# First pair's bound computed among its own projections, first scores placed straight behind the last query projection, second pair's rotary rows by DMA, key maxima from the staged copy

### Which function is being tuned?

```python
def layer(x):                                   # x: (4, 4096, 2048) float32
    h = layernorm(x)
    q = ((h @ Wqa) @ Wqb), 16 heads of 128: 64 plain + 64 with rope
    c_kv, k_pe = split(h @ Wkva, [512, 64])     # k_pe (with rope) is shared by all heads
    k_nope, v = split(c_kv @ Wkvb per head, [64, 128])
    k = concat(k_nope, rope(k_pe))
    scores = causal(q @ k.T * 128 ** -0.5)
    x = x + (softmax(scores) @ v) @ Wo
    h = layernorm(x)                            # H = 8192
    return x + (silu(h @ w_gate.T) * (h @ w_up.T)) @ w_down.T
```

### What was edited?

- The key norms (8 matmuls of ones against squared rotary keys, each followed by a VectorE maximum) are made two at a time behind groups 3 to 6, not eight behind group 4. The keys and values of pair 0 begin behind group 7 and end behind group 31, not 5 to 28.
- The bound's event is the 20th among them (group 26), where the maxima that pair 0 needs are there; the ScalarE and VectorE parts of the bound follow at groups 28 and 29.
- The scores of units 0 and 1 come before the last query norm, and wait for what was read of their score banks only.
- The rotary rows of the second buffers `keven[1]` and `kodd[1]` are copied by two DMAs of the SyncE queue, not by VectorE.
- For pairs from 1 on, the largest key is found from the bf16 copy in `kst` and the bank is free once that copy is made.

```diff
@@ -73,6 +73,10 @@
                 units.append(dict(u=len(units), T=T, P=P, hh=hh, j=j, k=k, m=m, c=128 * r if r > 0 else 0,
                                   diag=r >= 0, first=k == 0, last=k == len(order) - 1))
     return units, jobs
+
+
+FIRST_SIDE = 7
+BOUND_AT = 19
 
 
 def side_schedule(units, jobs, NP, NK, NV):
@@ -94,7 +98,8 @@
             slots.setdefault(room[(n * len(room)) // len(parts)], []).append(part)
     for jb in jobs:
         slots.setdefault(jb["last"] + 2, []).append((("L", jb["T"], 0), 0))
-    events = [("K", 0, ks) for ks in range(NK)] + [("V", 0, kp) for kp in range(NV)] + [("B", 0, 0)]
+    events = [("K", 0, ks) for ks in range(NK)] + [("V", 0, kp) for kp in range(NV)]
+    events.insert(BOUND_AT, ("B", 0, 0))
     done_at = {}
     for s in sorted(slots):
         for ev, part in slots[s]:
@@ -595,10 +600,10 @@
             e.wait_ge(sEvA, na)
             e.wait_ge(sKrot, NB)
 
-            def key_norms():
+            def key_norms(k0):
                 e.wait_ge(sKpSq, 1)
                 e.wait_ge(sXcp, 2 * NT)
-                for k in range(NK):
+                for k in range(k0, k0 + 2):
                     if k >= 2:
                         e.wait_ge(sKpX, k - 1)
                     e.matmul(aux[k % 2][:, 0:512], ones_b[0:64, :], keven[0][0:64, k * 512:(k + 1) * 512],
@@ -618,8 +623,11 @@
                 kind, P, k = ev
                 a = aux[ev_index[ev] % 2]
                 n = ev_index[ev]
-                if part == 0 and n >= 2:
-                    e.wait_ge(evicted[events[n - 2][0]], kind_no[events[n - 2]])
+                before = events[n - 2] if n >= 2 else None
+                if part == 0 and n >= 2 and before[0] == "K" and before[1]:
+                    e.wait_ge(sKcp, NK * (before[1] - 1) + before[2] + 1)
+                elif part == 0 and n >= 2:
+                    e.wait_ge(evicted[before[0]], kind_no[before])
                 elif part == 0:
                     e.wait_ge(sKpX, NK)
                 if kind == "K":
@@ -657,7 +665,7 @@
                     for k in range(3):
                         if P:
                             e.wait_ge(sKst[k], 32 * len(range(k, NK * P, 3)))
-                    e.wait_ge(sKpF, 3)
+                    e.wait_ge(sKpF, 33 if P else 1)
                     e.wait_ge(sQh[P % 2], 96 * (P // 2 + 1))
                 if u >= 2:
                     e.wait_ge(sExp, u - 1)
@@ -708,20 +716,22 @@
                         mm.then_inc(done, 1)
                     if g >= 1:
                         query_norm(g - 1)
-                    if g == 4:
-                        key_norms()
+                    if FIRST_SIDE - NK // 2 <= g < FIRST_SIDE:
+                        key_norms(2 * (g - FIRST_SIDE + NK // 2))
+                    if g == FIRST_SIDE:
                         e.wait_ge(sWkvb, 16 * KVC)
-                    if 5 <= g < 5 + NK + NV:
-                        for part in range(2):
-                            side(events[g - 5], part)
+                    if FIRST_SIDE <= g:
+                        ev = events[g - FIRST_SIDE]
+                        for part in range(1 if ev[0] == "B" else 2):
+                            side(ev, part)
+            e.wait_ge(sDmask, 16)
+            for u in range(2):
+                e.wait_ge(sQcp, NJB * NP - 1 + u)
+                e.wait_ge(sSqA, NJB * NP - 1 + u)
+                e.wait_ge(sQmul, NJB * NP - 1 + u)
+                scores(units[u])
             query_norm(NJB * NP - 1)
-            side(events[NK + NV], 0)
-            e.wait_ge(sQcp, NJB * NP)
-            e.wait_ge(sQrope, NJB * NP)
             e.wait_ge(sQx, NJB * NP)
-            e.wait_ge(sDmask, 16)
-            scores(units[0])
-            scores(units[1])
             for s in range(NU + 2):
                 if s + 2 < NU:
                     scores(units[s + 2])
@@ -902,10 +912,12 @@
             e.wait_ge(sXtr, 2 * NT)
             e.tensor_copy(out=keven[0][64:128, :], in_=kodd[0][0:64, :]).then_inc(sKpF, 1)
 
-            def key_max():
-                for k in range(NK):
+            def key_max(k0):
+                for k in range(k0, k0 + 2):
                     e.wait_ge(sKpN, k + 1)
                     e.tensor_reduce(kpm[:, k:k + 1], aux[k % 2][:, 0:512], axis=AX.X, op=ALU.max).then_inc(sKpX, 1)
+                if k0 + 2 < NK:
+                    return
                 e.wait_ge(sKpX, NK)
                 e.tensor_reduce(kpm[:, 8:9], kpm[:, 0:NK], axis=AX.X, op=ALU.max).then_inc(sKp2, 1)
 
@@ -915,6 +927,20 @@
                 e.tensor_reduce(qm[:, col:col + 1], bank[g % 2][:, 0:512], axis=AX.X, op=ALU.max).then_inc(sQx, 1)
 
 
+
+            def key_range(ev, keys):
+                kind, P, k = ev
+                if P:
+                    e.wait_ge(sKcp, NK * (P - 1) + k + 1)
+                e.tensor_reduce(kab[:, (P % 2) * 8 + k:(P % 2) * 8 + k + 1], keys, axis=AX.X, op=ALU.max,
+                                apply_absolute_value=True).then_inc(sKev, 1)
+                if k == NK - 1:
+                    e.wait_ge(sKev, kind_no[ev])
+                    e.tensor_reduce(kmx[:, P % 2:P % 2 + 1], kab[:, (P % 2) * 8:(P % 2) * 8 + NK], axis=AX.X,
+                                    op=ALU.max).then_inc(sKmax, 1)
+                    e.wait_ge(sKmax, P + 1)
+                    e.tensor_tensor(out=ksq[:, P % 2:P % 2 + 1], in0=kmx[:, P % 2:P % 2 + 1],
+                                    in1=kmx[:, P % 2:P % 2 + 1], op=ALU.mult).then_inc(sKsq, 1)
 
             def evict(ev):
                 kind, P, k = ev
@@ -930,15 +956,7 @@
                         if n >= 3:
                             e.wait_ge(sKst[n % 3], 32 * (n // 3))
                         e.tensor_copy(out=kst[n % 3][:], in_=a[:, 0:512]).then_inc(sKcp, 1)
-                    e.tensor_reduce(kab[:, (P % 2) * 8 + k:(P % 2) * 8 + k + 1], a[:, 0:512], axis=AX.X, op=ALU.max,
-                                    apply_absolute_value=True).then_inc(sKev, 1)
-                    if k == NK - 1:
-                        e.wait_ge(sKev, kind_no[ev])
-                        e.tensor_reduce(kmx[:, P % 2:P % 2 + 1], kab[:, (P % 2) * 8:(P % 2) * 8 + NK], axis=AX.X,
-                                        op=ALU.max).then_inc(sKmax, 1)
-                        e.wait_ge(sKmax, P + 1)
-                        e.tensor_tensor(out=ksq[:, P % 2:P % 2 + 1], in0=kmx[:, P % 2:P % 2 + 1],
-                                        in1=kmx[:, P % 2:P % 2 + 1], op=ALU.mult).then_inc(sKsq, 1)
+                    key_range(ev, kst[n % 3][:] if P else a[:, 0:512])
                 elif kind == "V":
                     e.wait_ge(sVmm, kind_no[ev])
                     if P >= 2 and k == 0:
@@ -950,7 +968,7 @@
                     e.tensor_tensor(out=kb2[:, P % 2:P % 2 + 1], in0=a[:, 0:1], in1=kpm[:, 8:9],
                                     op=ALU.add).then_inc(sB2, 1)
                     e.wait_ge(sB2, P + 1)
-                    e.wait_ge(sQx, NJB * NP)
+                    e.wait_ge(sQx, NJB * NP if P else (NJB - 1) * NP + 1)
                     e.tensor_scalar(out=bnd[:, P * NJB:(P + 1) * NJB], in0=qm[:, P * NJB:(P + 1) * NJB],
                                     scalar1=kb2[:, P % 2:P % 2 + 1], scalar2=None, op0=ALU.mult).then_inc(sB3, 1)
 
@@ -1020,17 +1038,14 @@
                                     in1=rope2[:, o:o + 512], op=ALU.add).then_inc(sQrope, 1)
                     if g >= 1:
                         query_max(g - 1)
-                    if g == 4:
-                        key_max()
-                    if 6 <= g < 6 + NK + NV:
-                        evict(events[g - 6])
+                    if FIRST_SIDE - NK // 2 <= g < FIRST_SIDE:
+                        key_max(2 * (g - FIRST_SIDE + NK // 2))
+                    if FIRST_SIDE + 1 <= g:
+                        evict(events[g - FIRST_SIDE - 1])
+                    if g == FIRST_SIDE + BOUND_AT + 3:
+                        bound(0)
+            evict(events[NK + NV])
             query_max(NJB * NP - 1)
-            evict(events[NK + NV])
-            bound(0)
-            e.wait_ge(sQn, NJB * NP)
-            e.wait_ge(sKpF, 1)
-            e.tensor_copy(out=keven[1][64:128, :], in_=kodd[0][0:64, :]).then_inc(sKpF, 1)
-            e.tensor_copy(out=kodd[1][0:64, :], in_=kodd[0][0:64, :]).then_inc(sKpF, 1)
             for k in range(3):
                 e.wait_ge(sQsA[k], 16 * len(range(k, NJB * NP, 3)))
                 e.wait_ge(sQsB[k], 16 * len(range(k, NJB * NP, 3)))
@@ -1260,6 +1275,13 @@
                             in_=qlst[:, slot * 512:(slot + 1) * 512]).then_inc(sQlS[slot], 16)
                 qn += 1
 
+            def bound(P):
+                sl = slice(P * NJB, (P + 1) * NJB)
+                e.wait_ge(sB3, P + 1)
+                e.activation(out=bnd[:, sl], in_=bnd[:, sl], func=AF.Ln, bias=epsb[:, 0:1]).then_inc(sB4, 1)
+                e.wait_ge(sB4, 2 * P + 1)
```

(17 more changed lines are left out.)

### Where does the old version spend its time?

The page is one execution under the profiler, slowest core; times in us unless marked ns, Lnnn a source line. Parts: engine busy times, 40 slices in busy tenths (PEclk is TensorE's granted clock), DMA queues, the critical chain, the costliest instruction groups (busy, mean ns, idle before and its releaser), DMA issues.

```text
span 3965.4 us, 62096 instructions; the slowest of 8 cores (3945.6 to 3965.4 us)
## 1 busy us (share of the span) xinstructions
PE 3822.9 (96%) x19280; PEld 1812.3 (46%) x19280; DVE 2569.7 (65%) x4036; ACT 1295.1 (33%) x1746; POOL 1536.3 (39%) x962
## 2 busy tenths in 40 slices
PE   6998998999999899999999999999999999999998
PEld 3444354555555344444444444444444444444443
DVE  4324667777777544677777777777777766666665
ACT  3323116888889823222222222222222200000000
POOL 0000213444443400444444444444444376644660
PEclk9999999999999999999999999999999999999999
DMA  9364314766211655433333333333333377676665
GB/s 227 106 154 133 88 63 91 123 120 125 61 34 33 131 160 184 113 83 86 85 87 80 80 80 80 80 81 84 86 81 80 91 263 243 224 262 224 236 216 177
DMA packets 204267, 499.31 MB, mean 126 GB/s; under 512 B 46512, under 2 KB 139824, under 8 KB 164528
## 3 DMA queue, kind: packets, MB, share of 16 engines
q1 hardware_dynamic: 155744, 294.78, 22.6%
q0 software_dynamic: 23760, 160.70, 21.5%
q10 hardware_dynamic: 24448, 39.85, 3.2%
HBM read 499.74 MB, written 148.90 MB: 164 GB/s over the span
## 4 chain that ended last, share of the span: by engine, by line
PE 86%; DVE 4%; ACT 4%; issue 3%; DMA 3%; DVEq 0%; ACTq 0%; POOL 0%; SPq 0%; POOLq 0%
PE psW L773 19%; PE bank L773 15%; PE psW L839 10%; PE bank L839 7%; PE psW L590 6%; PE stg L773 5%; PE psW L706 4%; PE psW L744 4%; PE psW L670 4%; PE bank L687 3%; ACT pring L1294 3%; PE stg L839 2%; PE bank L744 2%; DMA kodd<-kst 1%; DMA xring<-x 1%
## 5 line engine op out<-in xcount | busy, mean ns | idle before, releaser
L1294 ACT ACTIVATE pring<-psW,bnd 128x1024 bf16<-128x1024 f32 (+3 forms) x640 | 603.3, 982 | 64.9 <-PE psW L670 22.4
L1498 POOL TENSOR_TENSOR wsumu<-rawu 128x1024 bf16<-128x1024 bf16 x160 | 372.6, 2344 | 386.5 <-PE bank L773 198.0
L1498 POOL TENSOR_TENSOR wsumg<-rawg 128x1024 bf16<-128x1024 bf16 x160 | 337.0, 2121 | 404.4 <-PE psW L773 190.6
L1455 POOL TENSOR_TENSOR accf<-accf,hsum 128x512 f32<-128x512 f32 (+3 forms) x256 | 230.4, 900 | 384.2 <-DVE hsum L990 376.0
L687 PE MATMUL bank<-pring,vbuf 128*128 128x512 bf16 (+3 forms) x1280 | 339.8, 347 | 0.0
L773 PE MATMUL psW<-xs,wsumg 128*128 128x512 bf16 x1280 | 291.9, 379 | 0.2 <-issue 0.2
L773 PE MATMUL psW<-xs,wsumu 128*128 128x512 bf16 x1280 | 291.9, 379 | 0.0
L839 PE MATMUL psW<-wq,gop 128*128 128x512 bf16 x1280 | 282.8, 379 | 0.0
L1206 DVE TENSOR_TENSOR yacc<-psW,yacc 128x512 f32<-128x512 f32 x256 | 170.7, 688 | 101.7 <-PE psW L839 101.4
L773 PE MATMUL bank<-xs,wsumg 128*128 128x512 bf16 x1024 | 234.2, 379 | 0.1
L969 DVE TENSOR_TENSOR tpair<-pring 128x1024 bf16<-128x1024 bf16 x192 | 167.6, 873 | 82.5 <-ACT pring L1294 81.6
(11 more groups left out here) (250 smaller groups left out, 6660.5 us busy)
## 6 DMA issues: line engine op xcount, KB each, us to landing
gop<-gated_sc SPq DMA_DIRECT2D x112, 1024.0 KB, 6.2
gated_sc<-gsum SPq DMA_DIRECT2D x64, 896.0 KB, 6.5
xring<-x SPq DMA_DIRECT2D x32, 1024.0 KB, 8.6
wdb_sc<-wd POOLq DMA_DIRECT2D x32, 1024.0 KB, 11.4
rawg<-wg POOLq DMA_DIRECT2D x32, 1024.0 KB, 8.0
rawu<-wu POOLq DMA_DIRECT2D x32, 1024.0 KB, 8.5
xres<-x SPq DMA_DIRECT2D x16, 1024.0 KB, 5.4
x_sc<-xres SPq DMA_DIRECT2D x16, 1024.0 KB, 6.0
```

The lines of the kernel that those rows point to most:

```text
L1294: e.activation(out=two(pring, (u % PR) * 1024 + c, 512 - c), in_=two(psW, (u % 2) * 1024 + c, 512 - c), func=AF.Exp, bias=bnd[:, col:col + ...
L1455: e.tensor_tensor(out=out[:, o + c:o + 512], in0=accf[:, o + c:o + 512], in1=hsum[:, h + c:h + 512], op=ALU.add).then_inc(sAp, 1)
L1498: e.tensor_tensor(out=wsum[mat][:, k * 1024:(k + 1) * 1024], in0=r[:, a * 1024:(a + 1) * 1024], in1=r[:, b * 1024:(b + 1) * 1024], op=op). ...
```

### How fast was the old version?

| | us |
|---|---|
| median of the runs before | 3962.25 |
| fastest run | 3962.02 |
| profiled execution | 3966.9 |
| its span, slowest core (5) | 3965.4 |
| fastest core's span (0) | 3945.6 |
| busy: TensorE / VectorE / ScalarE / GpSimd | 3822.9 / 2569.7 / 1295.1 / 1536.3 |

### What was predicted before the run?

The prediction took TensorE to bound the kernel before and after, so only its standstills and slow stretches counted. Its terms 8.5 + 8 + 3.5 summed to 20 us, giving 3942 us, with a range of 3932 to 3953.

### Faster or slower?

The kernel needs nearly the same time, 0.42% less.

The changed kernel takes 3948.03 us (median of seven executions) against 3964.5 us for the kernel before in the same comparison: ratio 0.9958, 95% interval 0.9946 to 0.9971, so 16.5 us or 0.4% faster. Some executions of any kernel here show a lower TensorE clock on one die; they are left out of the ratios, and make the intervals of some experiments wide.

The account below looks back on a forecast made before the run.

Parts of the forecast that it names:

- The key norms: Stop within the projections: pairing the norm matmuls removes about 6.4 us, the slow matmuls afterwards another 2.1, together 8.5 us.
- The seam: From VectorE's start on the last group to unit 2's scores: nearly 7 us removed, with the value event 8 us.
- Attention: TensorE's waits for maxima of staged keys: releasing the bank one VectorE instruction earlier removes part of them, 3.5 us.
- The way to slower that was named: DMA row copies and moved value evictions delay first staged keys and last maximum, clock falls at handover, attention loses everything: 3966 us.

### Why was the prediction right, and which terms were off?

The forecast was 3942 us, 20 us faster, in a range of 3932 to 3953; measured were 3948.03 us, 16.5 us faster (ratio 0.9958, 0.9946 to 0.9971). The direction, the three places and the range were right. Each of the three terms was forecast too large, by 1.0, 0.6 and 1.5 us, and the reason given for part of the second was wrong.

**Main cause.** Between the query projections and attention, and once within the projections, TensorE stood still behind work of other engines that it did not need yet. The change took away waits, not work: on the profiled cores TensorE was idle for 67.5 us between the first projection and the output projection before and for 51.6 us after, and its busy time over the whole kernel stayed at 3821 us (3823 before), while the stretch from the first projection to the output projection shrank from 978.4 to 961.5 us (means of eight cores) and what follows it stayed at 2580 us.

**The key norms, forecast 8.5 us, measured 7.5.** The forecast was a stop of 8.1 us shortened to the norms' own 1.7, and 2.1 us of slow matmuls after it gone. With the norms spread two to a group and nothing else changed, the projection stretch fell from 212.11 to 204.65 us. Before, the eight matmuls and their maxima took the place of 8 us, and nine projection matmuls after them ran for 4.02 us, at half the normal pace; spread, the stretch shows a granted clock of 1.00 where it was 0.79. That the maxima set the pace explains only about half of the stop: for 3.51 us of it TensorE waited for VectorE to finish the group's rope and query maximum and reach the first key maximum. The step that was too large: the norms' own cost was taken as 1.7 us for eight matmuls. Each pair delays the next projection by 0.63 us (0.84 us from the start of the last matmul of 128 rows before the pair to the start of the next, less the usual 0.21), 2.5 us for the four.

**The seam, forecast 8 us, measured 7.4.** From the last group's rope to unit 2's scores 12.75 us became 6.14, and 0.85 us of value work moved behind the last projection; the forecast had "nearly 7" and 1. That unit 2 would wait for the last query maximum, 6 us after the rope, was exact: 6.03 us on six of the cores. The reason given for it was only partly right. The 2.4 us of row copies were counted as work to be taken off VectorE. In the kernel before, TensorE's first scores waited for the second of them (core 5):

```profile
622.24 1.86 PE L670 MATMUL psW<-qslot,keven 128*128 128x512 bf16 x4 [4.98 <-DVE kodd L1033]
```

With this single wait relaxed, so that the first pair no longer waits for the second pair's rows, and VectorE copying as ever, the seam fell from 12.75 to 9.14 us; and in the changed kernel VectorE's copies put back cost nothing (961.0 against 961.5 us for the stretch). So the copies cost 3.6 us through the wait, more than their own 2.4, as they stood behind the bound in VectorE's program and the scores, which did not need the bound either, queued behind both. The DMAs gave the seam nothing measurable: it was 9.14 us with either engine copying while bound and scores were late, and 6.14 and 6.19 us with them early. The early bound brought 0.4 us more, and the two units' scores ahead of the last norm 2.6 us (8.77 to 6.14).

**Attention, forecast 3.5 us, measured 2.0.** From unit 2's scores to the output projection 753.6 us became 751.6. The earlier release of the bank is worth 2.1 us on cores that no late DMA disturbs: with the maxima read from the bank again these took 704.5 us instead of 702.4 from the 41st exponential on, and the waits for the maximum returned at 2.5 us for each of the two banks. The forecast gave no working for its 3.5 us. It took the three largest waits of a core in which VectorE had also come late, 3.7 and 3.3 us in its value matmuls, and waits of that kind remain in the changed kernel (2.5 and 1.7 us on core 1, now for the copy). On a core without them the waits for the maximum were 5.9 us in all, of which 1.8 remain as waits for the copy, and the stretch from the 41st exponential on went from 705.2 to 702.4 us on the shortest cores. Against that, the first 40 exponentials took 0.7 us longer, 46.97 against 46.29 us. Its cause is not shown. It is less than what the cores of one run differ by (45.5 to 47.6 us before, 45.9 to 48.5 changed). Lead given back may be a part, as two exponentials run ahead and ScalarE then waits 2.57 us for the third unit's scores: with bound and scores both put back late, the shortest core had 45.03 us, against 45.88 in the changed kernel. But with the scores alone put back, so that nothing ran ahead, it still had 45.78.

**The way to slower that was named**, row copies by DMA and moved evictions that delay the first staged keys until attention gives back everything, did not occur. Without the DMAs the first 40 exponentials took 46.87 against 46.97 us. The rest of attention took 0.5 us less on the least disturbed cores (701.9 against 702.4 us), from differences that arise more than 350 us after the DMAs landed; their cause is open. TensorE's clock did fall at the seam, as named: 0.66 was granted over the 4 us from 608 us on in the changed kernel. But it was back at 0.92 in the next 4 us; in the kernel before, 0.50 was granted for 8 us from 616 us on.

The sum of what was measured is 7.5 + 7.4 + 2.0 = 16.9 us for the mean core, and the output projection and the feed-forward part took 0.7 us more; the medians of the whole times differ by 16.5.

### What carries over to other kernels?

Where a stage hands over to the next, list for the first work of the new stage what each wait stands for: a count on a shared semaphore (3 instead of 1) made the first pair wait for the second pair's data, and that one number, changed alone in the kernel before, was worth 3.6 us where the whole change took 6.6 from the seam. The copies moved to another engine were worth nothing beside it. A short serial exchange (matmul, maximum, matmul) in a stage bound by TensorE cost here a stop of 8 us and 4 us at half clock behind it. Spreading it over four groups took away 7.5 us, net of four insertions of 0.63 us each. For terms of one or two us, take the price of a short matmul from the gap to the next one of the other shape, and take waits from a core that no late DMA disturbed.

### What did the runs show that was not expected?

Two matmuls of 64 weight rows between matmuls of 128 cost 0.63 us, where twice the usual 0.21 was expected. TensorE's weight load idles 0.42 us ahead of them and again ahead of the projection, on all 32 occasions of the changed kernel (four groups, eight cores). Matmuls with 128 weight rows in the same place, those of the first keys, start 0.22 us apart on both sides. No run changes the number of rows alone. And the 41st exponential to the output projection takes 702.4 to 707.4 us on cores of the same run of the changed kernel; the cores fall apart in a few places, where VectorE waits for a DMA to free `kst`, the tile in which the next pair's keys are staged. Core 1 loses 2.0 us against core 0 between exponentials 180 and 200 and 2.2 between 260 and 280, and almost nothing from there on. Cores 0, 3, 5 and 7 (702.4 to 702.5 us) have no such wait from 655 us of the span on; cores 1, 2, 4 and 6 (706.9, 707.4, 705.7 and 706.9 us) have 7.2, 6.8, 5.7 and 6.1 us of it. Why the DMA lands late on these cores is not shown. VectorE's waits, core 1 (us in total, times, longest):

```profile
DVE kst L958 <- DMA kodd<-kst: 7.2, 3, 3.1
```

This spread is larger than the whole effect of the step on the key maxima, and only the least disturbed cores could show that step.
